# First router of a two-layer transformer kernel: choice on the logits in parts, two slot tables on ScalarE, gathered rows turned ahead of the block weights

**Trace summary.** How to read it: one execution, slowest core, us unless ns; L and a number is a source line. 1 busy time by engine, 2 the same in 40 slices (tenths; PEclk the granted TensorE clock), 3 DMA queues, 4 the chain that set the end, 5 groups by cost and what they waited for, 6 DMA issues and landing times. The chain is left out here.

```text
span 2051.3 us, 40368 instructions
## 1 busy us (share of the span) xinstructions
PE 1920.6 (94%) x15888; PEld 976.5 (48%) x15888; DVE 1541.8 (75%) x2024; ACT 1355.7 (66%) x2693; POOL 347.4 (17%) x340
## 2 busy tenths in 40 slices
PE   8947999994699999999999999999999999998996
PEld 5747899982233333333333333333333333356674
DVE  3564122215899999999999999999999999933554
ACT  3203444430378888888888888888888888874322
POOL 0003344422500100000000000000000000011573
PEclk9967999995599999999999999999999999999998
DMA  4314687849611231121321121231103000011235
GB/s 153 98 64 156 209 254 255 248 142 208 74 15 49 30 59 28 14 32 25 36 33 18 23 31 20 33 41 20 21 20 85 8 10 10 8 37 39 58 101 167
DMA packets 168432, 150.44 MB, mean 73 GB/s; under 512 B 89610, under 2 KB 136694, under 8 KB 167478
## 3 DMA queue, kind: packets, MB, share of 16 engines
q1 hardware_dynamic: 158838, 122.16, 26.1%
q0 software_dynamic: 9408, 25.70, 3.9%
HBM read 108.30 MB, written 32.37 MB: 69 GB/s over the span
## 5 line engine op out<-in xcount | busy, mean ns | idle before, releaser
L1123 DVE TENSOR_REDUCE maxp<-banks 128x2 f32<-128x1024 f32 x1024 | 1236.4, 1221 | 32.3 <-PE banks L1117 31.7
L1869 ACT ACTIVATE pring<-banks 128x512 f32<-128x512 f32 x2048 | 1111.0, 596 | 177.1 <-PE banks L1734 56.4
L1749 PE MATMUL banks<-pring,vcur 128*17 128x256 f32 x8192 | 641.2, 386 | 9.0 <-ACT osb L1863 8.1
L1734 PE MATMUL banks<-qst,kst 50*128 50x512 f32 x2048 | 511.3, 497 | 0.7 <-DMA qst<-maxima 0.7
L1117 PE MATMUL banks<-kst,qst 50*128 50x512 f32 x2048 | 421.9, 409 | 28.3 <-DMA qst<-qsp 10.6
L1734 PEld LDWEIGHTS banks<-qst,kst 50*128 50x128 f32 x2048 | 192.2, 184 | 430.5 <-ACT pring L1869 408.6
L1749 PEld LDWEIGHTS banks<-pring,vcur 128*17 128x17 f32 x8192 | 138.7, 95 | 379.9 <-issue 192.3
L843 ACT ACTIVATE hT<-banks,b 128x128 f32<-128x128 f32 x295 | 108.0, 368 | 188.7 <-PE banks L779 174.1
L1117 PEld LDWEIGHTS banks<-kst,qst 50*128 50x128 f32 x2048 | 197.8, 190 | 52.0 <-DVE maxp L1123 29.9
L981 DVE TENSOR_SCALAR yo<-banks,wblock 128x256 f32<-128x256 f32 x59 | 28.5, 484 | 224.8 <-PE banks L788 224.8
L1706 POOL TENSOR_TENSOR osb<-osb,pairs 64x512 f32<-64x512 f32 x31 | 39.5, 1274 | 718.8 <-DMA pairs<-osb 718.8
(11 more groups left out here) (358 smaller groups left out, 1216.6 us busy)
## 6 DMA issues: line engine op xcount, KB each, us to landing
w1r<-in_L_ffn_w SPq DMA_DIRECT2D x59, 640.0 KB
kst<-key_parts SPq DMA_DIRECT2D x18, 512.0 KB
key_parts<-ksp SPq DMA_DIRECT2D x32, 256.0 KB, 3.1
w2all<-in_L_ffn_w SPq DMA_DIRECT2D x12, 640.0 KB, 7.8
qst<-query_parts SPq DMA_DIRECT2D x90, 64.0 KB
kf<-in_kT SPq DMA_DIRECT2D x16, 256.0 KB, 5.8
vcur<-in_v SPq DMA_DIRECT2D x16, 256.0 KB, 9.1
yb<-expert_rows SPq DMA_DIRECT2D x8, 512.0 KB, 8.5
```

Source lines behind the costliest of these rows:

```text
L1123: return nc.vector.tensor_reduce(maxp[:, :, hp, qt, kb], ps[:, base:base + 2, :], X, ALU.max)
L1734: nc.tensor.matmul(ps[:, score_bank(n), :], kst[g % 2][rows, h, kt * P:(kt + 1) * P], qst[i][rows, h, :], start=True, stop=True).then_inc( ...
L1749: mm = nc.tensor.matmul(ps[VR * j:VR * j + VC, 7, cols], vcur[g % 2][:, 2 * m + j // 2, 2 * h + j % 2, :], pring[:, (G % 2) * HG + j, cols ...
L1869: nc.scalar.activation(pring[:, n % (2 * HG), :], ps[:, score_bank(n), :], ACT.Exp, scale=float(DH) ** -0.5).then_inc(exp_done, 1)
```

**Old kernel.**

- median of 3 runs: 2054.68 us (2050.35 to 2054.92)
- the profiled execution's own time: 2053.05 us
- its span: 2051.3 us
- TensorE busy: 1920.6 us (94%)
- VectorE busy: 1541.8 us (75%)
- ScalarE busy: 1355.7 us (66%)

**Computes.**

```python
def _forward(x, Wr, br, w1, b1, w2, b2, Wp1, bp1, Wp2, bp2):   # E, K = 12, 3
    logits = jnp.einsum('bsh,he->bse', x, Wr) + br
    probs = jax.nn.softmax(logits, axis=-1)
    top_vals, top_idx = jax.lax.top_k(probs, K)
    ew = jax.nn.softmax(top_vals, axis=-1)
    out = jnp.zeros_like(x)
    for e in range(E):
        sel = top_idx == e
        mask = sel.any(axis=-1)
        cnt = sel.sum()
        w_e = jnp.sum(jnp.where(sel, ew, 0.0)) / jnp.maximum(cnt, 1).astype(ew.dtype)
        h = jax.nn.relu(jnp.einsum('bsh,hi->bsi', x, w1[e]) + b1[e])
        h = jnp.einsum('bsi,ih->bsh', h, w2[e]) + b2[e]
        out = out + mask[..., None].astype(x.dtype) * (w_e * h)
    ...
x = x + _L0_attn_ref(_layernorm(x), ...)
x = x + _L0_ffn_ref(_layernorm(x), ...)
x = x + _L1_attn_ref(_layernorm(x), ...)
x = x + _L1_ffn_ref(_layernorm(x), ...)
```

**Modification.** The choice works on the logits instead of the probabilities and is cut in three parts for four tiles each. For the first pair of batches the parts stand behind the first three row maxima of each batch in attention 1's second pass; for the third batch they stand between the two last takings of logits; only those for the fourth are left in the router's stage. The probabilities of the top three are made afterwards, behind the token list, and their softmax follows there. ScalarE makes the slot tables of the second and third choice as relu(1 - (slot - column)^2), the square for each of 16 tiles, the Relu for all 16 at once. `block_hot` goes: which choice a listed pair belongs to is read from two further products, in banks 3 and 4, by a comparison with zero. TensorE turns the first two gathered blocks before it sums the expert weights, and VectorE copies them before it makes the block weights. `z_ready` now comes three times.

```diff
+            def choose_part(ch, lo, hi, part):
+                nt = hi - lo
+                if part == 0:
+                    for i in range(lo, hi):
+                        ch(nc.vector.max(top[:, i, :], z[:, i, :]))
+                elif part == 1:
+                    ch.wait()
+                    for i in range(lo, hi):
+                        ch(nc.vector.max_index(topi[:, i, :], top[:, i, :], z[:, i, :]))
+                    ch.wait()
+                    ch(nc.vector.tensor_copy(topf[:, lo:hi], topi[:, lo:hi]))
+                else:
+                    ch.wait()
+                    for k in range(TOP0):
+                        ch(nc.vector.tensor_tensor(hit[:, k, lo:hi, :], iota[:].unsqueeze(1).to_broadcast([P, nt, E0]),
+                                                   topf[:, lo:hi, k:k + 1].to_broadcast([P, nt, E0]), ALU.is_equal))
+                    ch.wait()
+                    ch(nc.vector.tensor_tensor(hsum[:, lo:hi], hit[:, 0, lo:hi], hit[:, 1, lo:hi], ALU.add))
+                    ch.wait()
+                    return nc.vector.tensor_tensor(hsum[:, lo:hi], hsum[:, lo:hi], hit[:, 2, lo:hi], ALU.add)
...
# attention 1, VectorE
+                        ch = Chain(dve)
+                        def choose_batch(c, it, part):
+                            t0 = 2 * TB * it + TB * c
+                            if part == 0:
+                                dve.wait_ge(lanes[c].z_done, it + 1)
+                            last = choose_part(ch, t0, t0 + TB, part)
+                            if part == 2:
+                                ch(last)
...
                                     nc.vector.tensor_reduce(L.nmax[:, i:i + 1], ps[:, L.bank + i, :], X, ALU.max,
                                                             negate=True).then_inc(L.nmax_done, 1)
+                                    if it and i < 3:
+                                        choose_batch(c, it - 1, i)
...
-                        for c in range(2):
-                            take_logits0(c, PAIRS_OF_BATCHES - 1)
+                        take_logits0(0, PAIRS_OF_BATCHES - 1)
+                        for part in range(3):
+                            choose_batch(0, PAIRS_OF_BATCHES - 1, part)
+                        take_logits0(1, PAIRS_OF_BATCHES - 1)
...
# router and expert stage, TensorE
                         for k in range(GROUPS):
-                            pe.wait_ge(hot_ready, 1 if k == 0 else 2 * k + 1)
                             for i in range(NT):
                                 n = k * NT + i
+                                if i == 0:
+                                    pe.wait_ge(hot_ready, k + 1)
+                                    pe.wait_ge(slots_ready, k + 1)
+                                if k:
+                                    nc.tensor.matmul(ps[:, 2 + k, 0:NBLK], slot_hot[:, n, :], block_tok[:, n, :],
+                                                     start=(i == 0), stop=(i == NT - 1))
                                 mm = nc.tensor.matmul(ps[:, 2, 0:NBLK], slot_hot[:, n, :], block_tok[:, n, :],
                                                       start=(n == 0), stop=(n == PAIRS - 1))
-                                if k:
-                                    mm = nc.tensor.matmul(ps[:, 3, 0:NBLK], slot_hot[:, n, :], block_hot[:, n, :],
-                                                          start=(n == NT), stop=(n == PAIRS - 1))
                         mm.then_inc(list_mm, 1)
-                        pe.wait_ge(total_ready, 1)
-                        nc.tensor.matmul(ps[:, 4, 0:2 * E0], ones[:], total[:], start=True, stop=True).then_inc(count_mm, 1)
...
-                        pe.wait_ge(count_mm, 1)
                         pe.wait_ge(owners_ready, 1)
                         turn(0)
                         turn(1)
+                        pe.wait_ge(total_ready, 1)
+                        nc.tensor.matmul(ps[:, SB, 0:2 * E0], ones[:], total[:], start=True, stop=True).then_inc(count_mm, 1)
                         pe.wait_ge(w2_in, 16 * E0)
                         hidden(0)
# ScalarE
+                        act.wait_ge(slots_known, 1)
+                        for k in range(1, GROUPS):
+                            for n in range(k * NT, (k + 1) * NT):
+                                nc.scalar.activation(slot_hot[:, n, :], upto16[:], ACT.Square, scale=-1.0, bias=slot_f[:, n:n + 1]
+                                                     ).then_inc(slots_near, 1)
+                            g = slice(k * NT, (k + 1) * NT)
+                            act.wait_ge(slots_near, NT * k)
+                            act.wait_ge(slots_ready, k)
+                            nc.scalar.activation(slot_hot[:, g], slot_hot[:, g], ACT.Relu, scale=-1.0, bias=ones[:, 0:1]
+                                                 ).then_inc(slots_ready, 1)
+                        act.wait_ge(z_ready, 3)
+                        nc.scalar.activation(etop[:], dtop[:], ACT.Exp).then_inc(ez_ready, 1)
# VectorE
-                        choose_start(ch, NT, E0, z_ready)
-                        choose_top(dve, ch, NT, E0, ez_ready)
-                        choose_hits(ch, NT, E0, TOP0)
-                        ch.wait()
-                        ch(tt(hsum[:], hit[:, 0], hit[:, 1], ALU.add))
-                        ch.wait()
-                        tt(hsum[:], hsum[:], hit[:, 2], ALU.add).then_inc(hits_ready, 1)
+                        choose_part(ch, NT - TB, NT, 0)
+                        choose_part(ch, NT - TB, NT, 1)
+                        choose_part(ch, NT - TB, NT, 2).then_inc(hits_ready, 1)
+                        tt(z[:], z[:], top[:, :, 0:1].to_broadcast([P, NT, E0]), ALU.subtract).then_inc(z_ready, 1)
...
+                        nc.vector.tensor_copy(slot_f[:], slot_i[:]).then_inc(slots_known, 1)
                         ch(nc.vector.tensor_copy(block_f[:], block_i[:]))
-                        ch(nc.vector.tensor_copy(slot_f[:], slot_i[:]))
                         for k in range(GROUPS):
                             g = slice(k * NT, (k + 1) * NT)
-                            ch(tt(block_hot[:, g], ...is_equal))
-                            ch(tt(slot_hot[:, g], ...is_equal))
+                            ch(tt(block_tok[:, g], ...is_equal))
+                            if k == 0:
+                                tt(slot_hot[:, g], ...is_equal).then_inc(slots_ready, 1)
                             ch.wait()
-                            tt(block_tok[:, g], block_hot[:, g], token..., ALU.mult).then_inc(hot_ready, 1)
-                            if k:
-                                dve.wait_ge(hot_ready, 2 * k)
-                                nc.vector.tensor_scalar(block_hot[:, g], block_hot[:, g], float(k * NB * S), None,
-                                                        ALU.mult).then_inc(hot_ready, 1)
+                            tt(block_tok[:, g], block_tok[:, g], token..., ALU.mult).then_inc(hot_ready, 1)
...
-                        # tsum, trec, wtop from etop: here, ahead of the wait for list_mm
+                        # zsum, zrec from ez: here; then, behind source_i:
+                        for k in range(1, TOP0):
+                            ch(nc.vector.tensor_scalar(later[:, k - 1], ps[:, 2 + k, 0:NBLK], 0.0, float(k * NB * S), ALU.is_gt, ALU.mult))
+                        ch(tt(etop[:], etop[:], zrec[:].unsqueeze(2).to_broadcast([P, NT, TOP0]), ALU.mult))
+                        ch.wait()
+                        ch(tt(target[:], target[:], later[:, 0], ALU.add))
+                        tt(dtop[:], etop[:], etop[:, :, 0:1].to_broadcast([P, NT, TOP0]), ALU.subtract).then_inc(z_ready, 1)
+                        ch.wait()
+                        ch(tt(target[:], target[:], later[:, 1], ALU.add))
...
+                        dve.wait_ge(ez_ready, 3)
+                        # tsum, trec, wtop: here; then whit, chosen, total as before
...
                         take_x(0)
                         take_x(1)
+                        # past, cnt, crec, we: here instead of ahead of take_x(0)
```

More of the change, by code:

```diff
@@ L250, in build @@
             upto = s0("upto", [P, P])
+            upto16 = s0("upto16", [P, P], F16)
+            hsum = s0("hsum", [P, NT, E0])
             token_i = s0("token_i", [P, NT], I32)
@@ L309, in copy_constants @@
                 nc.vector.tensor_copy(upto[:], upto_i[:])
+                nc.vector.tensor_copy(upto16[:], upto_i[:])
                 nc.vector.tensor_copy(token[:], token_i[:])
@@ L582, in _ @@
                                     take_logits0(c, it - 1)
-                            for L in lanes:
+                            for c, L in enumerate(lanes):
                                 for i in range(TB):
@@ L599, in _ @@
                                 norm_vector(dve, it, rows_of(it, c), L.late)
-                        for c in range(2):
-                            take_logits0(c, PAIRS_OF_BATCHES - 1)
```

(72 more changed lines are left out.)

**Outcome.** Run time stayed within half a per cent, down by 0.4%.

The changed kernel takes 2046.45 us (median of 6 runs, 2044.38 to 2048.0) against 2054.8 us (6 runs, 2050.35 to 2060.42) of the kernel before: a ratio of 0.996 with a 95% interval of 0.9944 to 0.9975, 8.35 us less at the medians and 5 to 11.5 us by the interval. Forecast were 2045.7 us in a range of 2042.0 to 2050.0.

What follows compares the result with a forecast made beforehand. Bound by a serial chain, VectorE working through the router alone while TensorE is mostly idle. Savings of 5.9, 2.8 and 0.6 us sum to 9.3, shaded to 9: 2045.7 us, range 2042.0 to 2050.0.

Steps and rivals of the forecast that it cites:

- the choice of the top three: Router, last logits to hsum: four tiles left after the last logits, no trip to ScalarE; 8.2 us today, saving 5.9 us.
- The tables: Slot_f to reading of the list: ScalarE makes two of three slot tables; 13.4 against 16.2 us, saving 2.8 us.
- The turned rows: Token list to hidden layer: turns leave the wait for the totals, softmax moves behind the list; 0.6 us off 6.9.
- The parts between the row maxima: Attention 1: parts of the choice fit the gaps between row maxima; nothing charged.
- strongest way to a slower kernel: ScalarE squares about 0.45 us, list 4 us later, parts delay attention 1: 2 us slower, 2057 us; slower given 0.03.

**Why the prediction held in time and missed in one term.**

**The main cause of the gain is the choice of the top three.** The prediction said that a serial chain of small operations on VectorE holds the expert stage back, and that 5.9 us of it go when twelve of sixteen tiles are chosen in VectorE's idle time and the softmax leaves the search. From the last logits to hsum it took 8.18 us before and 2.58 after, 5.60 us less. Put into the kernel before alone, the choice brought the time down to 0.9978 of it (0.9968 to 0.9987), by 4.7 us, and by the trace 4.4: its 5.6 us, less the 1.2 us that its softmax costs behind the list. That is 4.4 of the 7.15 us that the whole change gains in the traces. With the choice on logits but left whole, the stretch took 5.92 us; so 3.3 us come from the parts and 2.3 us from the logits, of which 1.1 us are left once the softmax behind the list is paid.

**The tables are the step that failed.** The prediction gave 2.8 us to two slot tables moved to ScalarE, from an estimate of 0.22 us for a square over 128 elements. The trace shows 16 squares in 4.78 us, 0.29 us from start to start and 0.386 us each, and the Relu at 2.00 us as estimated: 6.7 us a table and 13.5 us for both, not 11.5. (The prediction's own terms, 32 squares of 0.22 us and two Relus of 2.0 us, add up to 11.0; the other half microsecond has no term.) From slot_f to the reading of the list it went from 16.23 to 15.57 us, 0.66 us gained. The estimate took the cost per element of a 512-element copy and too little for the instruction itself: at the Relu's 1 ns an element the 128 elements are an estimated 0.13 us, so more than half of a square does not go with its elements. The Trainium skill, page "VectorE: DVE Perf Modes", section "The TRN2 errata", gives for ScalarE from SBUF 224 cycles and one an element at 1.2 GHz; by its figures a square would be an estimated 0.293 us, and the trace agrees with that for the distance between two squares, not for the 0.386 us of one.

That ScalarE was the limit there the prediction had right, and also VectorE's remaining 9 us (143.34 to 152.32). What it did not ask is whether the move was needed: with all three tables on VectorE the list came after 15.08 us, sooner than with two on ScalarE, and with only the third on ScalarE after 13.01 us. So moving two tables gave nothing: without `block_hot` and its scalings this stretch is 1.15 us shorter, and the two tables on ScalarE took 0.5 us of that back.

**The turned rows came out as sized.** For turning the gathered rows ahead of the sum of the expert weights the prediction took off 0.6 us, because the softmax that moved behind the list would eat most of the new order's worth; it was 0.80 us (6.91 to 6.11 from the reading of the list to the first expert matmul). With the old order in the changed kernel it took 8.46 us, so the order is worth 2.35 us. Of the 1.55 us that were paid for it, 1.18 us are the softmax, as the kernel with the choice alone shows (8.09 us), and 0.37 us the two comparisons with zero (`later`) and their addition. TensorE now waits 4.1 us for the first gathered rows and 0.4 us for the second, but what ends last in the changed kernel is VectorE: it is busy from 158.91 us without a pause, has `total` in work until 164.53 and begins only at 164.44 to copy the rows turned from 162.92 on. Copies ahead of `total` on VectorE are untried.

**The parts between the row maxima cost nothing that can be seen**, and the prediction charged nothing for them. From the first matmul to the third batch's logits two profiles of the kernel before took 116.4 and 119.9 us and the changed kernel 119.8. The 3.5 us are a fall of TensorE's granted clock from 1.0 to 0.5 (2.4 to 1.2 GHz) during the small router matmuls of attention 1 (from about 82 us to 89), which shows with and without the change.

**The sum.** The stretches give 5.60 us up to hsum, 0.09 up to slot_f, 0.66 up to the reading of the list and 0.80 up to the first expert matmul, 7.15 us where the forecast had 9.3, shaded to 9. The medians gave 8.35 us and the interval 5 to 11.5, so the time came within 0.8 us of the forecast although 2.1 us of its sum were not there. That closeness is in part luck, and no evidence for the table term. Where the 1.2 us between trace and medians lie stays open: what follows the first expert matmul took between 1879.7 and 1886.1 us in eight profiles, the kernel before alone 1881.4 and 1885.2, and the difference is smaller than that.

The prediction's strongest way to a slower kernel, squares of 0.45 us that do not overlap and parts that delay attention 1, did not come: the squares are 0.29 us apart, and the parts fit.

**What to carry to other kernels.**

In a serial router chain, first take off what can be decided before the last input arrives: a choice by rank needs no softmax, and the tiles that are ready can be chosen in the gaps of the stage before (5.60 us here). Then count what moved to a later place: the softmax still cost 1.2 us behind the list. Before moving a table to another engine, price it there by its count of instructions as well as its elements (0.29 us for 128, 2.00 us for 2048), and share the work so that both engines end together: one table of three moved brought the list 2.1 us sooner than none moved (15.08 to 13.01 us), two moved brought it 0.5 us later (15.57). Where an expected gain is below half a per cent, sum the stretches of the trace as well, since single executions of the kernel before alone spread from 2050.4 to 2061.2 us, by more than the effect.

**What was not expected of the hardware.**

The granted clock of TensorE fell from 1.0 to 0.5 (2.4 to 1.2 GHz) in the middle of attention 1 in five of eight profiles, kernels with and without the change among them. In four of them it fell while TensorE ran 32 matmuls of 12 columns, in the fifth about 1 us behind them; from 70 us on the engine had not been idle for more than 0.16 us at a time. It cost 3.5 us where it lasted from 82 to 89 us and about 1 us where it began at 85 (117.3 us from the first matmul to the third batch's logits, against 116.2 to 116.4 without a fall). What decides whether it falls is open: the 32 matmuls begin up to 1.4 us apart in the profiles, TensorE's first matmul, released by the landing of the first weights, at 8.00 to 9.63 us. The two latest starts showed no fall, but one start of 8.05 us showed none either.

On VectorE the product `block_tok` with its 16-bit first operand and fp32 second one takes 1.14 us for 944 elements, as long as the comparison of two fp32 operands. The Trainium skill, page "VectorE: DVE Perf Modes", section "The perf-mode tier table", has twice the rate for `tensor_tensor` on bf16 and 2293 ns for 2048 fp32 elements; the trace agrees on the second with 2283 ns for the slot table of 2048 elements, made from fp32 operands, and no router table here had both operands in 16 bits.
